# Second attention of an eight-layer stack: keys and values by pairs of groups, plain output products, packed weights staged and dequantised in the attention

**Profile.** The page is one execution under the profiler, slowest core; times in us unless marked ns, Lnnn a source line. Parts: engine busy times, 40 slices in busy tenths (PEclk is TensorE's granted clock), DMA queues, the critical chain, the costliest instruction groups (busy, mean ns, idle before and its releaser), DMA issues.

```text
span 670.5 us, 9596 instructions; the slowest of 8 cores (661.6 to 670.5 us)
## 1 busy us (share of the span) xinstructions
PE 631.6 (94%) x3546; PEld 509.7 (76%) x3546; DVE 444.8 (66%) x811; ACT 340.3 (51%) x765; POOL 119.7 (18%) x123
## 2 busy tenths in 40 slices
PE   6899899999999999999999999999899988799696
PEld 2699788888888989898887688886677757675253
DVE  6777747786866686867778657734556527777833
ACT  3556536565655666556656224446677546611101
POOL 1100002122221222212212000000134334610000
PEclk9899999999999999999999999999999989899899
DMA  7576500311111112110302055342443444597910
GB/s 223 170 191 216 190 1 15 113 64 63 64 64 64 64 41 87 47 71 9 114 13 100 27 189 188 120 131 95 158 136 116 148 166 189 196 319 261 257 52 9
DMA packets 16573, 79.45 MB, mean 118 GB/s; under 512 B 2384, under 2 KB 3664, under 8 KB 9616
## 3 DMA queue, kind: packets, MB, share of 16 engines
q1 hardware_dynamic: 16528, 78.84, 36.0%
HBM read 78.70 MB, written 0.13 MB: 118 GB/s over the span
## 4 chain that ended last, share of the span: by engine, by line
PE 70%; DVE 13%; issue 6%; ACT 4%; DMA 4%; POOL 2%; SPq 0%; ACTq 0%; POOLq 0%; DVEq 0%
PE banks L791 16%; PE banks L793 16%; PE banks L792 16%; PE banks L1041 7%; PE banks L809 6%; PE banks L813 3%; PE banks L997 2%; DVE w_A_lo L1560 2%; DVE nbias L1585 1%; DMA pk<-in_packed_w 1%; DMA raw_A<-in_w_q 1%; DVE PT_lo L1414 1%; PE banks L1072 1%; ACT w_A_hi L1275 1%; DMA raw_B<-in_w_o 1%
## 5 line engine op out<-in xcount | busy, mean ns | idle before, releaser
L1805 POOL TENSOR_SCALAR prob<-prob,rinv 128x768 f32<-128x768 f32 x80 | 73.4, 920 | 330.8 <-DVE rinv L1589 330.7
L1369 ACT ACTIVATE PT_hi<-banks 128x384 fp32r<-128x384 f32 x160 | 70.2, 491 | 58.4 <-PE banks L1041 58.1
L1414 DVE TENSOR_TENSOR PT_lo<-banks,PT_hi 128x384 fp32r<-128x384 f32 x160 | 81.4, 550 | 1.5 <-ACT PT_hi L1369 1.3
L1362 ACT ACTIVATE prob<-banks,nbias 128x768 f32<-128x768 f32 x80 | 72.4, 905 | 12.3 <-DVE nbias L1585 11.5
L1041 PE MATMUL banks<-ident,prob 128*128 128x128 f32 x480 | 67.8, 277 | 10.0 <-DVE PT_lo L1414 8.4
L1585 DVE TENSOR_REDUCE nbias<-banks 128x1 f32<-128x768 f32 x80 | 75.3, 942 | 1.8 <-PE banks L793 1.7
L1041 PEld LDWEIGHTS banks<-ident,prob 128*128 128x128 f32 x480 | 54.0, 140 | 15.2 <-issue 9.3
L791 PE MATMUL banks<-KX_hi,QX_hi 128*128 128x512 f32 (+1 forms) x160 | 56.0, 350 | 1.5 <-DVE QX_lo L1576 1.5
L792 PE MATMUL banks<-KX_lo,QX_hi 128*128 128x512 f32 (+1 forms) x160 | 54.4, 340 | 0.0
L793 PE MATMUL banks<-KX_hi,QX_lo 128*128 128x512 f32 (+1 forms) x160 | 54.2, 339 | 0.0
L791 PE MATMUL banks<-PT_hi,VX_hi 128*128 128x512 f32 (+1 forms) x144 | 52.8, 367 | 0.0
(11 more groups left out here) (295 smaller groups left out, 1520.6 us busy)
## 6 DMA issues: line engine op xcount, KB each, us to landing
raw_B<-in_w_o SPq DMA_DIRECT2D x15, 1024.0 KB, 6.0
raw_A<-in_w_q SPq DMA_DIRECT2D x12, 1024.0 KB, 5.0
scale<-in_scale_w SPq DMA_DIRECT2D x6, 1024.0 KB, 9.8
raw_A<-in_w_ex SPq DMA_DIRECT2D x4, 1024.0 KB, 5.7
raw_B<-in_w_ex SPq DMA_DIRECT2D x4, 1024.0 KB, 5.3
raw_A<-in_w_gu SPq DMA_DIRECT2D x6, 512.0 KB, 3.9
raw_Q<-in_w_q SPq DMA_DIRECT2D x3, 1024.0 KB, 10.6
pk<-in_packed_w SPq DMA_DIRECT2D x6, 512.0 KB, 8.4
```

What stands on the lines that cost most here:

```text
L1362: copy(probs(block, u)[:, :], S[u % 2], ACT.Exp, bias=nbias[:, u % 4:u % 4 + 1], accum_out=rsum[:, u % 4:u % 4 + 1]).then_inc(sem("exp"), 1)
L1369: copy(turned_probs(block, u, 0, half), src, ACT.Copy).then_inc(sem("hi"), 1)
L1414: tt_(dst, src, f32(hi_), ALU.subtract).then_inc(sem(done), 1)
L1805: nc.gpsimd.tensor_scalar(p[:, :], p[:, :], rinv[:, u % 4:u % 4 + 1], 1.0, ALU.mult, ALU.mult)\
```

**Timings so far.**

| what | value |
|---|---|
| median of 3 runs | 669.4 us (667.95 to 683.79) |
| the profiled execution | 672.27 us, span of its slowest core 670.5 us |
| PE busy over the span | 631.6 us (94%) |
| DVE, ACT, POOL busy | 444.8 (66%), 340.3 (51%), 119.7 us (18%) |
| PE busy, 580 to 600 us | 18.65 of 20 us, granted clock 0.91 |
| PE busy, 630 to 640 us | 6.26 of 10 us, granted clock 0.66, DMA share 0.92 |

**Reference program.**

```python
x = x + L0_xattn(ln(x), ctx)      # quantised product
x = x + L0_ffn(ln(x))             # gate/up/down
x = x + L1_xattn(ln(x), ctx)      # 32 heads, 4 kv heads
x = x + L1_ffn(ln(x))             # 8 experts, top 2
x = x + L2_xattn(ln(x), ctx)      # "attention2": the change is here ...
x = x + L2_ffn(ln(x))             # "ffn2": ... and here
x = x + L3_xattn(ln(x), ctx)      # one head, features = ctx
x = x + L3_ffn(ln(x))             # router of 64, top 8

def L2_xattn(latents, context):   # 32 heads of 128, 8 kv heads, 256 queries, 512 + 256 keys, width 512
    kv = concat([context, latents], axis=1)
    q, k, v = latents @ Wq, kv @ Wk, kv @ Wv
    q, k = rms_norm(q, q_norm_w), rms_norm(k, k_norm_w)          # by head
    probs = softmax(einsum("bhgqd,bhkd->bhgqk", q, k) / sqrt(128))
    return einsum("bhgqk,bhkd->bhgqd", probs, v) @ Wo

def L2_ffn(x, w1, s1, w2, s2, w3, s3):                           # hidden 1376
    W1, W3, W2 = (dequant_q40(w, s) for w, s in ((w1, s1), (w3, s3), (w2, s2)))   # 4-bit, groups of 64
    return (silu(x @ W1.T) * (x @ W3.T)) @ W2.T
```

**Change tried.** Keys and values are projected for two groups at a time, two tiles of rows to a step (256 columns; `K4`, `V4`), their weights in half-size slots CK and CV. The output weights alternate between raw slots F and G and are used unsplit: `PW` copies the heads, `Wo` makes four plain matmuls in two halves of the array's columns, issued between the two units of the next group. Scores of the next group follow each turning. Two buffers each for nibbles and scales are filled from group 0 on; chunks 0 to 6 are dequantised in attention2 and 7 to 9 in ffn2.

```diff
-BUFFERS = 3
+BUFFERS = 2
-POOL_SHARE = {"w_gu": 0, "w_dn": 0, "w_k2": 0, "w_o4": 1, "w_xk": 1}
+POOL_SHARE = {"w_gu": 0, "w_dn": 0, "w_k2": 0, "w_xk": 1}
...
+    def dequantised(n):
+        return [("DS", n), ("PK", n + 2)], [("DM", n, 0)], [("DM", n, 1), ("SC", n + 2)]
+    chunk = {g: dequantised(g - 2) for g in range(2, n_kv - 1)}
...
+    def ahead(g, before=(), between=()):
+        return [("T", 2 * g), ("S", 2 * g + 2), *before, ("X", 2 * g + 2), *between, *([("Wo", g - 1)] if g else []),
+                ("T", 2 * g + 1), *(output(g + 1) if g else []), ("S", 2 * g + 3), ("X", 2 * g + 3), ("R", 2 * g + 2)]
...
-        out += [("T", 2 * g), *s0, ("T", 2 * g + 1), *s1, *([("QR", 3)] if g == 4 else []), *x0, *x1, *(scaled(g - half - 1) if g > half else []), *r0, *r1,
-                *([("Wo", g - 1)] if g else []), *of("KT", g + 2), *([("W", ("E", "w_o4", n_kv - 1)), ("PK", 2)] if g == half + 1 else []),
...
+    d = chunk[3]
+    out += [*ahead(3), V(2, 2), second_ready(3), *d[0], ("QP", 3), *values_split(3), ("W", ("C", "w_xk", 0)), K(3, 0), *d[1], ("KT", 5), K(3, 1), *d[2], ("PW", 3)]
...
+    five, six = dequantised(5), dequantised(6)
+    out += [("T", 2 * last), ("Wo", last - 1), *five[0], ("T", 2 * last + 1), *five[1], ("ck", 1), ("PP", last), ("ck", 2), *five[2],
+            *six[0], *scaled(6), ("fold4",)]
     return out + followed(5, [[]]) + [("ck", 3)]
...
-    out = [("begin",), ("xT", 5), *dequantised(4), ("SC", 8), ("PK", 7), ("GT", 0), *dequantised(5), ("SC", 9), ("PK", 8), ("GT", 1),
-           ("hT", 0), *dequantised(6), ("PK", 9), ("W", queries), ("W", rows), ("GT", 2), ("hT", 1), *dequantised(7), ("hT", 2),
-           ("D2", 0), ("D2", 1), *dequantised(8), ("D2", 2), *dequantised(9), ("D2", 3)]
+    out = [("begin",), ("SC", 8), ("xT", 5), *dequantised(7, True), ("GT", 0), *dequantised(8, False), ("GT", 1), ("W", queries), ("W", rows), ("hT", 0),
+           *dequantised(9, False), ("GT", 2), ("hT", 1), ("D2", 0), ("D2", 1), ("hT", 2), ("D2", 2), ("D2", 3)]
...
+                elif k in ("K4", "V4"):
+                    for n in range(2):
+                        at = (2 * s + n) * P
+                        for kt in range(KT):
+                            m = mm3(g[:, n * 2 * HD:n * 2 * HD + 2 * HD], over(H, lambda h: h[:, kt, at:at + P]),
+                                    over(w_, lambda t: t[:, kt * 2 * HD:kt * 2 * HD + 2 * HD]), kt == 0, kt == KT - 1)
...
                 elif k == "Wo":
-                    w_ = weights("B")
+                    slot = output_slot(step[1])
                     pe.wait_ge(sem("g_done"), heads_out[0])
+                    pe.wait_ge(sem("dma_" + slot), landed["w_o4", step[1]])
                     g = bank_g()
-                    for h in range(4):
-                        for part in range(2):
-                            m = nc.tensor.matmul(g, OX4[:, h, :], w_[part][:, h * D:h * D + D], start=h + part == 0,
-                                                 stop=h == 3 and part == 1)
+                    for h in range(2):
+                        for half in range(2):
+                            head = 2 * half + h
+                            m = nc.tensor.matmul(g[half * OWN:half * OWN + OWN, :], OXC[:, head, :], raw[slot][:, head * D:head * D + D],
+                                                 start=h == 0, stop=h == 1)
```

More of the change, by code:

```diff
@@ L60, in query_slot, with output_slot @@
 def query_slot(g):
-    return "B" if g == 0 else "A" if g % 2 else "Q"
+    return ("AB", "QR")[g // 2 % 2][g % 2]
+def output_slot(g):
+    return "FG"[g % 2]
 def tiles_of(block):
@@ L123, in width_of @@
 def width_of(load):
-    return {"w_dn": D, "w_gu": SLOT // 2}.get(array_of(load), SLOT)
+    return {"w_dn": D, "w_gu": SLOT // 2, "w_k4": SLOT // 2, "w_v4": SLOT // 2}.get(array_of(load), SLOT)
 def piece(step):
@@ L159, in adds @@
     if k == "SC":
[L160 removed]
+        return {f"dma_scale{step[1] % BUFFERS}": 16}
     if k == "DS":
@@ L344, in experts_steps @@
 def experts_steps():
-    loads = [("AB"[e % 2], "w_ex", e) for e in range(EXPERTS)] + [("A", "w_v4", 0)]
-    keys = ("C", "w_k4", 0)
+    loads = [("AB"[e % 2], "w_ex", e) for e in range(EXPERTS)] + [("A", "w_q4", 0)]
+    keys, values = ("CK", "w_k4", 0), ("CV", "w_v4", 0)
     parts = split(loads[1], 2)
@@ L351, in experts_steps @@
         out += [("W", loads[n]) for n in (e + 3,) if n < len(loads)]
-        out += [("EX", e, tt) for tt in range(TT)] + split(loads[e + 2], 2)
+        out += [("EX", e, tt) for tt in range(TT)] + (split(loads[e + 2], 2) if e + 2 < EXPERTS else [])
         out += [("E", e + 1, tt) for tt in range(TT)]
-        out += [*([("W", keys)] if e == 0 else []), *(split(keys, 4)[2 * e - 2:2 * e] if e else [])]
+        out += [*([("W", keys), ("W", values)] if e == 0 else []), *((split(keys, 2) + split(values, 2))[2 * e - 2:2 * e] if e else [])]
     return out + followed(4, [[("EX", EXPERTS - 1, tt)] for tt in range(TT)])
@@ L363, in attention2_steps @@
     n_kv = KV_HEADS[4]
-    half = n_kv // 2
+    last = n_kv - 1
     def queries(g):
[L368 to L419, removed]
-        out += [("T", 2 * g), *s0, ("T", 2 * g + 1), *s1, *([("QR", 3)] if g == 4 else []), *x0, *x1, *(scaled(g - half - 1) if g > half else []), *r0, *r1,
-                *([("Wo", g - 1)] if g else []), *of("KT", g + 2), *([("W", ("E", "w_o4", n_kv - 1)), ("PK", 2)] if g == half + 1 else []),
[L422 to L427, removed]
@@ new lines, in queries, with output, brought, K @@
+        return [("W", (query_slot(n), "w_q4", n)) for n in (g, g + 1) if n < n_kv]
+    def output(g):
+        return [("W", (output_slot(g), "w_o4", g))] if g < n_kv else []
+    def brought(slot, array, i):
+        return [("W", (slot, array, i))] if i < n_kv // 2 else []
+    def K(i, s):
+        return ("K4", i, s)
+    def V(i, s):
+        return ("V4", i, s)
+    def keys_split(i):
+        return [*split(("CK", "w_k4", i), 2), *brought("CK", "w_k4", i + 1)]
+    def values_split(i):
+        return [*split(("CV", "w_v4", i), 2), *brought("CV", "w_v4", i + 1)]
@@ new lines, in dequantised @@
+    def dequantised(n):
+        return [("DS", n), ("PK", n + 2)], [("DM", n, 0)], [("DM", n, 1), ("SC", n + 2)]
+    chunk = {g: dequantised(g - 2) for g in range(2, n_kv - 1)}
+    cross = split(("C", "w_xk", 0), 4)
+    def ahead(g, before=(), between=()):
+        return [("T", 2 * g), ("S", 2 * g + 2), *before, ("X", 2 * g + 2), *between, *([("Wo", g - 1)] if g else []),
+                ("T", 2 * g + 1), *(output(g + 1) if g else []), ("S", 2 * g + 3), ("X", 2 * g + 3), ("R", 2 * g + 2)]
@@ new lines, in second_ready @@
+    def second_ready(g):
+        return ("R", 2 * g + 3)
+    out = [("begin",), *brought("CK", "w_k4", 1), ("W", (query_slot(1), "w_q4", 1)), *brought("CV", "w_v4", 1), *queries(2), *output(0),
+           K(0, 0), K(0, 1), *turned(4), K(0, 2), V(0, 0), *keys_split(1), ("QP", 0), *queries(4), V(0, 1), ("KT", 0), ("QR", 0), V(0, 2), *output(1),
+           ("S", 0), ("X", 0), ("S", 1), ("X", 1), ("R", 0), *values_split(1), ("R", 1), ("KT", 1), K(1, 0), K(1, 1), ("PK", 0), ("SC", 0)]
+    out += [*ahead(0), K(1, 2), second_ready(0), ("QP", 1), *queries(6), V(1, 0), *keys_split(2), ("KT", 2), V(1, 1), ("QR", 1), ("PW", 0),
+            ("PK", 1), ("SC", 1)]
@@ new lines, in attention2_steps @@
+    out += [*ahead(1), V(1, 2), second_ready(1), ("QP", 2), *values_split(2), K(2, 0), ("KT", 3), K(2, 1), ("PW", 1)]
+    d = chunk[2]
+    out += [*ahead(2), K(2, 2), second_ready(2), *d[0], ("QR", 2), V(2, 0), *d[1], *keys_split(3), ("KT", 4), V(2, 1), *d[2], ("PW", 2)]
+    d = chunk[3]
+    out += [*ahead(3), V(2, 2), second_ready(3), *d[0], ("QP", 3), *values_split(3), ("W", ("C", "w_xk", 0)), K(3, 0), *d[1], ("KT", 5), K(3, 1), *d[2], ("PW", 3)]
+    d = chunk[4]
+    out += [*ahead(4), K(3, 2), second_ready(4), *d[0], ("QR", 3), V(3, 0), *d[1], ("KT", 6), *d[2], ("PW", 4)]
@@ L428, in attention2_steps @@
+    d = chunk[5]
+    out += [*ahead(5), V(3, 1), second_ready(5), *d[0], ("KT", 7), *d[1], V(3, 2), *cross[0:4], *d[2], ("PW", 5)]
+    d = chunk[6]
+    out += [*ahead(6, cross[4:6], cross[6:8]), ("ck", 0), second_ready(6), *d[0], *d[1], ("PW", 6), *d[2]]
+    five, six = dequantised(5), dequantised(6)
+    out += [("T", 2 * last), ("Wo", last - 1), *five[0], ("T", 2 * last + 1), *five[1], ("ck", 1), ("PP", last), ("ck", 2), *five[2],
+            *six[0], *scaled(6), ("fold4",)]
     return out + followed(5, [[]]) + [("ck", 3)]
@@ L431, in ffn2_steps @@
 def ffn2_steps():
-    queries, rows = ("R", "w_xq", 0), ("Q", "ctx_rows", 0)
-    def dequantised(n):
-        return [("DS", n), *scaled(n)]
-    out = [("begin",), ("xT", 5), *dequantised(4), ("SC", 8), ("PK", 7), ("GT", 0), *dequantised(5), ("SC", 9), ("PK", 8), ("GT", 1),
-           ("hT", 0), *dequantised(6), ("PK", 9), ("W", queries), ("W", rows), ("GT", 2), ("hT", 1), *dequantised(7), ("hT", 2),
```

(151 more changed lines are left out.)

52 lines of the change are left out of this document (20 added, 32 removed).

**Outcome.** Faster: a run takes 1.1% less time than it did.

The changed kernel takes 662.1 us (median, fastest execution 660.8), the kernel before beside it 669.7 us: ratio 0.9889, 95% interval 0.9852 to 0.9926. On a second chip the ratio was 0.9838, interval 0.9812 to 0.9865. The kernel is faster, by 7.6 us where 18.4 us were forecast (669.4 to 651), and 662.1 lies just above the range of 642 to 662.

A forecast was written before the change was run, and what follows sets the result against it. TensorE was taken to pace the second attention, loads and dequantisation the feed-forward behind it. Both on the chain: 669.4 - 14 (feed-forward) - 5 (attention) = 650, said as 651 us for colliding loads, range 642 to 662.

The forecast's parts named there:

- the narrower matmuls: Second attention, key and value products: 288 of 512 columns made into 576 of 256 cost about 2 to 4 us more.
- the plain output product: Second attention: eight records of the unsplit output product take 1.8 us, as much as the split product's 1.87 us.
- the feed-forward falls from 33.1 us to 18 to 20: Second feed-forward: with chunks 0 to 6 ready, last scales' load and its products bound it; about 14 us go.
- the attention loses 6 to 10 us of waits and slow clock: Second attention: two buffers and scores issued a unit earlier take these away; 5 us net of the narrower matmuls.
- The way to the other side: Second attention: dequantisation on VectorE starves TensorE, its clock falls, over 20 us lost, 676 us; slower given 0.06.

**Why the direction was right and the size wrong.**

The main cause of the 7.6 us: three of the six chunks that the second feed-forward used to dequantise left it, and it fell from 31.9 us to 26.1 us on the mean core (24.6 on a second chip), 5.7 of the 9.0 us by which the mean core's span got shorter. With these chunks put back alone, and with two buffers as in the changed kernel, it took 42.2 us and the kernel 676.1 and 677.1 us.

*That the narrower matmuls cost 2 to 4 us more, far less than their durations suggest:* right that the starts decide, wrong in the sum. At the 0.13 us that it read, 576 of them come to 74.9 us, 7.6 more than 288 wide ones at 1.87 us for eight (67.3 us), not 2 to 4. In the changed kernel records of 256 columns last 0.28 us but start 0.113 to 0.118 us apart, which makes 65 to 68 us: they cost nothing more. The Trainium skill says of the engine's busy time, in "Trainium Kernel Development and Optimization", section "Performance Expectations", that it is a bad measure of how close a kernel is to its roofline (the most that the hardware allows), because matmuls are pipelined. The trace agrees: TensorE is 94% busy before and after, though the time fell. "TensorE: Matmul & The Clock Gate", section "Back-to-back issue gap", of the Trainium skill gives 262 cycles for the isolated gap of a matmul of 256 columns, an estimate of 0.11 us at 2.4 GHz; the starts here are near it.

*That the plain output product costs as much as the split one:* right, 1.94 us for eight records against 1.87 us.

*That the feed-forward falls from 33.1 us to 18 to 20, 14 us less:* this step failed; the term measured 5.7 us on the mean core and 3.4 between the slowest cores of the two profiles, in two ways. First, the estimate took the last loads and their products as the bound and left out the gate and up products, which TensorE must do after the layer's input in any case. With the last loads cut to 8 columns a row, so that nothing waits for them, every core takes 24.0 us, of which these products are 10.7 us. The most that could go was therefore 9 us of the slowest core's 33.1, not 14. Second, the loads did not leave with the dequantisation: with two buffers the load for chunk n+2 is issued only when chunk n is used, so the last scales are asked for in the feed-forward itself. On the slowest core they took 12.94 us from issue to landing, and its stage 29.8 us; over the cores the stage went from 24.0 to 29.8 us. Even without that delay the kernel took 659.8 to 661.1 us (667.2 in an execution at a lower granted clock), so the delay is the smaller part of the 11 us missed; the floor of 24.0 us and the attention are the larger.

*That the attention loses 6 to 10 us of waits and slow clock, 5 net:* this step failed too, in size. It lost 1.1 us on the mean core, 2.3 with the experts ahead of it. The waits for turned probabilities did go (6.7 to 2.3 us on one core), and others took their place: in sum TensorE waited 10.0 us in the attention on the mean core before and 9.3 us after. Two causes are shown. The third key projection waits 3.1 us for the latents, because the pairwise order leaves no projection of context rows between; with one value projection moved there the wait was 0.3 us and the attention 3.7 us shorter (2.5 together with the experts), some 1 us of it because the granted clock no longer fell to its lower level after the wait, as it had on five of the eight cores. And VectorE's dequantisation stands ahead of the low parts that TensorE needs: with chunks 4 to 6 taken back out of the attention, loads and all, it was 2.2 us shorter, with the work on chunks 0 to 4 cut to a few columns 3.4 us.

*The way to the other side, VectorE starving TensorE for over 20 us:* the mechanism is there, its size is not; 2.2 to 3.4 us in the two runs just named.

**What to carry to other kernels.**

When work moves ahead of a stage, price what is left by the stage's own chain, product by product, before subtracting: here a chain of 24.0 us, mostly matmuls, bounded a stage that was counted at 19. An idle stretch of the pacing engine can cost more than its length, as the granted clock may fall after it: here 2.8 us of waiting and, on five of eight cores, 1.7 us more at the lower clock. Dequantising early does not load early; with n buffers the last n loads start only when their forerunners are used, so look at when they are issued. And when projections are cut into smaller pieces, check that something independent still stands between a producer and the product that needs it.

**What the runs showed of the hardware.**

The same load took different times on two cores of one execution. The last scales of the second feed-forward, 768 KB, landed 7.0 us after their issue on core 0 of the changed kernel and 12.9 us on core 1 (operands, size in KB, us to landing):

```profile
scale<-in_scale_w SPq DMA_DIRECT2D x1, 768.0 KB, 7.0
```

```profile
scale<-in_scale_w SPq DMA_DIRECT2D x1, 768.0 KB, 12.9
```

Core 1 is 2.7 us later in its span there. Over the same 8 us of the program, core 0 first, the two moved data at nearly the same rate, but core 1's DMA engines were busier for it (columns as above):

```profile
606.00:614.00 8.00, 8.00 (x74) 5.10 (x72) 6.14 (x11) 1.13 (x3) 0.00 (x0) 1.00 0.86 311
```

```profile
608.70:616.70 8.00, 8.00 (x74) 5.09 (x72) 4.80 (x9) 1.13 (x3) 0.00 (x0) 1.00 0.99 303
```

In this execution the four odd cores had the longer feed-forwards (26.1 to 29.8 us against 24.0 to 24.4), on the second chip cores 0 and 7. The Trainium skill, "HBM Reference", section "Specifications (TRN2)", says that two cores of a pair share a domain's bandwidth of about 716 GB/s; no run here shows whether sharing is the cause.

The experts, which none of the experiments' edits touches, come at two levels on single cores of the changed kernel, 49.1 and 50.7 us. On the changed kernel's core 0, at 50.7 us, the granted clock was 0.83 between 380 and 390 us; on core 1, at 49.1 us, it was 1.00:

```profile
380.00:390.00 10.00, 10.00 (x45) 8.29 (x44) 5.94 (x21) 3.47 (x6) 0.00 (x0) 0.83 0.59 179
```

```profile
380.00:390.00 10.00, 9.52 (x56) 8.40 (x57) 7.24 (x24) 3.86 (x7) 0.55 (x1) 1.00 0.38 101
```

A difference of 1.6 us in one stage of one core is therefore no result; the stage readings above are means of eight cores.
